# Stacking K for two attentions: one 8-row transfer per copy in place of transfers with a repeated source

### Which function is being tuned?

```python
x = x + _L0_attn_ref(_layernorm(x), ...)   # causal
x = x + _L0_ffn_ref(_layernorm(x), ...)
x = x + _L1_attn_ref(_layernorm(x), ...)   # not causal
x = x + _L1_ffn_ref(_layernorm(x), ...)
# in each attention: 16 heads, 8 columns of q and k per head
scores = jnp.einsum('bqhd,bkhd->bhqk', q, k) * scale   # (layer 1: / SCALE)
probs = jax.nn.softmax(scores, axis=-1)
```

### Which lines change?

K's set of three transfers per half (a 3-row, a 2-row and a 1-row block, each with its part's rows read repeatedly through a broadcast source) becomes six transfers, one for each copy of a part: 8 rows of 8 KB from scratch to 8 partitions. Q's three transfers stay as they are, and so do the bytes, the addresses, the order of the queue's other work and what waits for what; the count that `stacked` has to reach follows the number of transfers (18 per batch where it was 12). Both attentions get the same edit; the first one's is shown.

```diff
--- before.py
+++ after.py
@@ -20,6 +20,8 @@
 DQ = 8
 PARTS = 3
 PRODS = 6
+COPIES = (((0, 3, 0), (3, 2, 0), (5, 1, 0)),
+          ((0, 1, 0), (1, 1, 0), (2, 1, 0), (3, 1, 1), (4, 1, 1), (5, 1, 2)))
 KQ = PRODS * DQ
 KM = KQ + PARTS
 TWO_ONES = (0x3F803F80 - 0x3F800000) / 2**23 + 1.0
@@ -132,7 +134,7 @@
 
         LANDED = 16 * 5
         SPILLED = 4 * 16
-        STACKED = 12 * 16
+        STACKED = 2 * 16 * sum(len(c) for c in COPIES)
         MROWS = 2 * 16
 
         with nc.Block() as block:
@@ -166,11 +168,10 @@
                             sp.wait_ge(s_full, 2 * UNITS * PAIRS * (b - 1))
                     for a, dst in ((0, QA), (1, KA)):
                         src = scratch[b, a, half].rearrange("i (d r) t -> i d (r t)", d=DQ)
-                        for r0, n, i in ((0, 3, 0), (3, 2, 1), (5, 1, 2)):
+                        for r0, n, i in COPIES[a]:
                             row = 64 * half + DQ * r0
-                            part = src[0:n] if a == 0 else src[i:i + 1].broadcast_to([n, DQ, PAIRS * T])
                             sp.dma_start(dst[row:row + DQ * n, b % 2, :, :].rearrange("n r t -> n (r t)"),
-                                         part).then_inc(stacked, 16)
+                                         src[i:i + n]).then_inc(stacked, 16)
 
                 def fill(first, n):
                     if first == 0:
...
```

### What does the profiler show before the change?

How to read it: one execution, slowest core, us unless ns; L and a number is a source line. 1 busy time by engine, 2 the same in 40 slices (tenths; PEclk the granted TensorE clock), 3 DMA queues, 4 the chain that set the end, 5 groups by cost and what they waited for, 6 DMA issues and landing times. The chain is left out here.

```text
span 1771.5 us, 24539 instructions
## 1 busy us (share of the span) xinstructions
PE 1312.0 (74%) x8202; PEld 595.4 (34%) x8202; DVE 911.5 (51%) x1552; ACT 775.8 (44%) x1499; POOL 807.8 (46%) x861
## 2 busy tenths in 40 slices
PE   3588888888706861299999989999999950059981
PEld 1233333333505850022222222222222240048881
DVE  4466666665321324277677767777776133012223
ACT  1266666667202322056566556566655510024330
POOL 3133333333044430047576757576766604744441
PEclk9998999999657985589999999999999965579996
DMA  2332232230043742221212222122211104137765
GB/s 69 78 90 78 83 92 87 60 78 22 1 112 101 200 114 73 53 56 46 71 44 62 58 48 60 46 62 56 71 35 27 38 13 109 50 88 203 195 195 154
DMA packets 143449, 140.83 MB, mean 79 GB/s; under 512 B 22992, under 2 KB 117648, under 8 KB 140272
## 3 DMA queue, kind: packets, MB, share of 16 engines
q1 hardware_dynamic: 123568, 118.52, 25.6%
q0 software_dynamic: 7104, 14.66, 2.4%
q10 hardware_dynamic: 12672, 6.29, 1.3%
HBM read 98.17 MB, written 40.47 MB: 78 GB/s over the span
## 5 line engine op out<-in xcount | busy, mean ns | idle before, releaser
L775 POOL TENSOR_TENSOR A_prob_sums<-A_probs 128x1024 f32<-128x1024 f32 x128 | 302.4, 2362 | 195.7 <-ACT A_probs L915 174.2
L820 DVE TENSOR_REDUCE A_neg_max<-A_work 128x2 f32<-128x1024 f32 x256 | 312.1, 1222 | 144.5 <-PE A_work L1010 143.3
L915 ACT ACTIVATE A_probs<-A_scores 128x512 f32<-128x512 f32 x512 | 277.7, 596 | 189.9 <-PE A_scores L999 186.1
L1024 PE MATMUL A_o<-A_probs,A_v 128*64 128x512 f32 x1024 | 276.6, 619 | 2.4 <-ACT A_ctxT L922 2.4
L1532 ACT ACTIVATE F_hT<-F_hp,F_w 128x256 f32<-128x256 f32 x252 | 105.4, 471 | 300.2 <-PE F_hp L1500 299.0
L332 ACT ACTIVATE A_probs<-A_scores 128x512 f32<-128x512 f32 (+1 forms) x384 | 179.6, 521 | 91.3 <-PE A_scores L403 91.2
L1592 POOL DMA_INDIRECT results<-F_ys,F_xs x126 | 121.3, 962 | 163.5 <-DVE F_ys L1555 142.9
L1489 PE MATMUL F_tp<-identf,F_xs 128*128 128x128 f32 x126 | 26.6, 294 | 175.4 <-DMA F_xs<-x_slots 175.1
L257 DVE TENSOR_REDUCE A_neg_max<-A_work 128x8 f32<-128x1024 f32 x64 | 78.4, 1226 | 114.4 <-PE A_work L421 114.4
L1010 PE MATMUL A_work<-k_stack,q_stack 48*128 48x512 bf16 x512 | 106.0, 394 | 39.0 <-DMA k_stack<-qk_scratch 32.8
L1510 PEld LDWEIGHTS F_yp<-F_w,F_hT 128*128 128x128 f32 x1008 | 122.1, 192 | 3.2
(11 more groups left out here) (207 smaller groups left out, 1998.2 us busy)
## 6 DMA issues: line engine op xcount, KB each, us to landing
A_recip<-A_recips SPq DMA_DIRECT2D x64, 256.0 KB, 4.0
F_w<-in_L_ffn_w SPq DMA_DIRECT2D x63, 258.0 KB, 3.2
F_w<-in_L_ffn_w SPq DMA_DIRECT2D x63, 256.0 KB, 3.4
qk_scratch<-A_qk_parts SPq DMA_DIRECT2D x64, 192.0 KB, 3.2
x_slots<-zero SPq DMA_DIRECT2D x16, 520.0 KB, 3.6
F_xs<-x_slots SPq DMA_DIRECT2D x63, 130.0 KB, 3.4
q_stack<-qk_scratch SPq DMA_DIRECT2D x32, 192.0 KB
k_stack<-qk_scratch SPq DMA_DIRECT2D x32, 192.0 KB
```

The lines of the kernel that those rows point to most:

```text
L775: pool.tensor_tensor(PS[:, s % 3, c], PT[:, n % RING], PT[:, n % RING + 1], ALU.add)\
L820: dve.tensor_reduce(M[:, g % 2, v, 2 * i:2 * i + 2], WORK[:, m % 2], AX.X, ALU.max, negate=True).then_inc(w_free, 1)
L915: act.activation(PT[:, n % RING, half, :], S[:, half, :], ACT.Exp, scale=scale).then_inc(exp_done, 1)
L1024: i = pe.matmul(O[DV * half:DV * half + DV, :], V[:, kt, at:at + DV], PT[:, n % RING, half, :], start=(kt == 0), stop=(kt == TT - 1))
```

### How fast was the old version?

| | |
|---|---|
| median of three runs | 1769.89 us |
| the profiled execution: its own time, its span | 1773.37 us, 1771.5 us |
| busy share of the span: PE, PEld, DVE, ACT, POOL | 74%, 34%, 51%, 44%, 46% |
| first attention, 64 to 455 us | PE busy 337.05 of 391 us, granted clock 0.94 |
| second attention, 736 to 1410 us | PE busy 650.34 of 674 us, granted clock 0.97 |
| 716 to 736 us, head of the second attention | no engine busy |
| SyncE's DMA queue (q1) over the span | 118.52 MB, 25.6% of 16 engines |
| store of the parts to scratch, 192 KB, x64 | 3.2 us from issue to landing (median) |
| restack of Q, of K, 192 + 128 + 64 KB, x32 each | landing not recorded |

### What happened to the run time?

Change in run time: -1.6%.

The changed kernel took 1745.42 us (median of 4 runs, 1739.83 to 1747.74) against 1772.72 us for the kernel before in the same set (4 runs, 1768.84 to 1777.42): a ratio of 0.984, with an interval of 0.9803 to 0.9877. The profiled execution has a span of 1744.5 us.

A forecast was written before the change was run, and what follows sets the result against it. The stack itself was taken to bound the kernel twice, at the attention heads and in waits for maxima; 18 us plus 5 us, together about 22 us, from 1769.9 to 1748 us, range 1737 to 1763.

The forecast's parts named there:

- what the repeated source does: K's restack: repeated-source transfers dealt by copies, three and two at a time; about 2.9 engines at 21 GB/s each.
- the strongest counter-case: K's copies: each 8-row transfer on one DMA engine, 37 us, some 20 us more per head, about 1810 us; slower 0.06.
- the heads: Head of each attention: stack lands some 4 us after the last issue instead of 13.4; about 9 us each, 18 us.
- The term for the issues: SyncE's queue: six issues of some 0.4 us replace a set of 1.85 to 1.97 us, about 0.5 us more per half.
- the maxima: First attention's later batches: small transfers into q_stack no longer queue behind long K lists; 5 of 13.5 us saved.

### Why the total was right and its parts were not

**The main cause.** The kernel became 27 us faster mainly because, in the first attention, a small transfer no longer waits in SyncE's queue behind K's long ones: this gave some 18 of the 27 us. In each of seven batches TensorE stood 1.3 to 4.0 us waiting for a group of rows of maxima, which is issued right behind the first half of the next batch's restack. With K split into single copies in that half alone the kernel took 1759.01 us (ratio 0.9897) and the waits fell from 13.5 to 1.7 us; with the same split in the second half alone it took 1779.08 us (0.9997) and they stayed. With K's transfers untouched and these small transfers issued from ScalarE's queue, at the same moment behind the copy that makes the rows, it took 1761.98 us (0.9908), and the waits fell to 1.5 us.

**Right: what the repeated source does.** The prediction said that a transfer with a repeated source is dealt to the DMA engines by its copies, three and two at a time, and so leaves a long tail on few engines. At the head of the second attention the tail ran at 0.18 of sixteen engines before, about three engines and towards its end two (0.13), and at 0.51 after. The number of packets fits it too: over the whole execution those under 512 B grew from 22992 to 24112, by 1120, which is 35 in each of the 32 half restacks. If every transfer leaves one small packet on each engine that it uses, six transfers on 8 engines leave 48, and transfers on 3, 2 and 8 engines leave 13: a difference of 35. The Trainium skill, in "DMA: Bandwidth & Descriptors", section "Rules for kernel authors", says the same as a rule: a leading zero-stride broadcast of c copies confines the whole transfer to at most c engines. This trace agrees, with about 2.9 engines busy before and 8.2 after.

**Right: the strongest counter-case did not come.** It was that an 8-row transfer goes to a single engine, at about 1810 us. The 8.2 busy engines exclude it.

**Wrong in size: the heads.** The head of an attention is the stretch in which TensorE waits for the first batch's stack. The step was that the stack lands some 4 us after the last issue instead of 13.4 us, 9 us at each head and 18 us in all. In the second attention it landed 9.0 us after it. The two waits for the first stack fell by only 3.4 and 4.2 us in the changed kernel, and with K split for the first batch of each attention alone the kernel gained about 6 us (ratio 0.9968, interval 0.9929 to 1.0007, which also holds none). The error was to take the landing of a store (3.2 us) for a list that has to be drained: in the tail 8 engines, not 16, work on it, and each moved 13 GB/s where the few had moved 21 GB/s. The term for the issues was off as well, but small: about 0.5 us more per half was forecast, and six plain issues took 2.05 us where three repeated ones had taken 1.97 us.

**Right in mechanism, wrong in size: the maxima.** The prediction named the queueing behind the long lists, and then took only 5 of the 13.5 us of waits for it. 12.8 us of them went, and with them some 8 us of TensorE's busy time: 335.08 us at a granted clock of 0.94 before, 326.77 us at 0.97 after, for the same matmuls. Behind one wait of 1.44 us the granted clock fell to 0.50, the lower of the two levels (1.2 GHz), and the stretch took 3.07 us more than after the change. It was the wait with the lowest clock behind it: in the 8 us behind the seven waits the clock was 0.79, 0.58 and 0.66 at three and 1.00 at four. Six more falls came right behind another wait, of 1.1 us, that both kernels have, and only three of those are left after the change. How a wait for the maxima bears on a fall that comes later is not shown; that the low stretches went from nine to three, up to 400 us, is. The prediction priced the waits by their own length and did not ask what they did to the clock. With K split in the first half alone, the whole term measured some 18 us.

**Missed: the second attention's loop.** Nothing was forecast there. With its batches 1 to 7 alone changed the kernel took 1772.48 us (ratio 0.9973, 0.994 to 1.0006), and in the trace the loop took 665.0 us where kernels with this loop unchanged took 668.4 to 672.2 us. No single wait accounts for it, and the time does not show it clear of noise; this stays open.

The parts add up: 0.3% from the heads, 1.0% from the first half in the first attention, none from the second half, 0.3% from the second attention's loop make 1.6%, and the whole change measured 1.6%; only the 1.0% is clear of noise by itself. The heads gave some 12 us less than forecast, the maxima some 13 us more, and the second loop perhaps 5 us that nobody forecast. So it is luck that a total of 22 us lay within 6 us of the 27 us measured: the two main misses cancelled.

### What carries over to other kernels?

A wait of TensorE for a tiny transfer is a question about the transfers issued just ahead of it in the same queue: shorten their lists, or give the small one a queue of its own. Either was worth 16 to 18 us here; issuing it ahead of both halves of the lists, in the same queue, only moved the wait to the next small transfer (15.1 us in place of 13.5, 1781.61 us). And price repeated short waits in a dense matmul loop from the whole loop, clock included, and not from the waits' own length nor from the stretch behind one of them: 13.5 us of waits were worth some 18 us here.

### What did the runs show that was not expected?

- A queue of its own for 6 KB transfers gained as much as shortening the lists. The Trainium skill, in "DMA: Bandwidth & Descriptors", section "Rules for kernel authors", says that spreading transfers over several issuing engines does not help bandwidth and only saves issue time. This case agrees that bandwidth was not the gain, since the same bytes moved in the same lists. But the saving was not issue time either: in the second batch the two small transfers took 1.41 us to issue from SyncE's queue and 1.43 us from ScalarE's, both from 0.03 us after the rows were ready. What was saved was the place in the queue, 13.5 us of waits down to 1.5 us and some 16 us of the kernel's time, so for a small transfer behind long ones the rule is too narrow.
- More DMA engines on plain 8-row transfers were slower each: 8.2 engines at 13 GB/s against 2.9 at 21 GB/s. Why was not tried. With K split for the first batch of each attention alone, the second attention's first stack took 17.9 us from the first issue to the first matmul, with the same transfers that took 15.4 us in the changed kernel (19.7 us before), and that difference is open too.
- Stretches that nothing touched differ by up to 6 us between single executions: from the end of the first attention to the restack of the second it was 265.7 us before and 272.0 us after. A stage read from one pair of traces is no better than that here.
